# Another order of each engine's work in the steps of an attention stage

### Which function is being tuned?

```python
x = _layernorm(x + _L0_attn_ref(x, ...))          # the Mamba block
x = _layernorm(x + _L0_ffn_ref(x, ...))           # the block below

def _L0_ffn_ref(x, Wqkv, bqkv, Wo, bo, g1, be1, g2, be2, Wg, W1, b1, W2, b2):
    ...
    def _mha(x, Wqkv, bqkv, Wo, bo):
        S, B, _ = x.shape
        hd = D // H                                # 128 // 4
        qkv = x @ Wqkv.T + bqkv
        q, k, v = jnp.split(qkv, 3, axis=-1)
        to_heads = lambda t: t.reshape(S, B, H, hd).transpose(1, 2, 0, 3)
        q, k, v = (to_heads(q), to_heads(k), to_heads(v))
        scores = jnp.einsum('bhqd,bhkd->bhqk', q, k) * (1.0 / np.sqrt(hd))
        att = jax.nn.softmax(scores, axis=-1)
        o = jnp.einsum('bhqk,bhkd->bhqd', att, v)
        o = o.transpose(2, 0, 1, 3).reshape(S, B, D)
        return o @ Wo.T + bo
    ...
        logits = xf @ Wg.T
        idx = jnp.argmax(logits, axis=-1)          # the expert of a token
    ...
    y = _layer_norm(x + _mha(x, Wqkv, bqkv, Wo, bo), g1, be1)
    z = _layer_norm(y + _moe(y, Wg, W1, b1, W2, b2), g2, be2)
    return z
```

### What does the change do?

It acts on the lists of ScalarE, VectorE and TensorE in the attention stage; GpSimd's and the loads stay. On TensorE a step now begins with the scores of pair i; the transposes of x follow, then the output product of pair i - 1, queries and keys of pair i + 1, the transposes of the normalised output (now into pO instead of pB), those of y, the ranks, the projection, the gate logits, the transposes of the probabilities of pair i, and the values of pair i + 1. The copies of the probabilities stand at the end of the step on ScalarE and VectorE, the value copy behind them, and VectorE begins with maximum and subtraction. The number and shape of the instructions stay. The scores now wait for the copies of the previous pair's probabilities out of pS. In the diff below the bodies of parts that only move are cut short.

```diff
+            def qk_copy(i):
+                act.wait_ge(s_qk, i + 1)
+                wait_if(act, s_sc, i, 1, 0)
+                nc.scalar.activation(qT[:], pA[:, 0], ACT.Identity, bias=bqs[:, 0:1], scale=SCALE).then_inc(s_qkc, 1)
+                nc.scalar.activation(kT[:], pA[:, 1], ACT.Identity, bias=bq[:, 1:2]).then_inc(s_qkc, 1)
             x_copy(0)
+            qk_copy(0)
             def step(i, k, q2, first, second, third, fourth):
-                if first:
-                    act.wait_ge(s_qk, i + 1)
...
-                    nc.scalar.activation(kT[:], pA[:, 1], ACT.Identity, bias=bq[:, 1:2]).then_inc(s_qkc, 1)
-                if second:
-                    act.wait_ge(s_pt, i)
-                    wait_if(act, s_o, i, 1, -1)
-                    nc.scalar.copy(prT[:, 0:2], pS[:, 0:2, 1]).then_inc(s_pta, 1)
-                if third:
-                    act.wait_ge(s_yt, i - 1)
-                    wait_if(act, s_l, i, 1, -2)
-                    nc.scalar.copy(yT[:], pB[:, 0:T]).then_inc(s_ytc, 1)
-                if second:
-                    act.wait_ge(s_ot, i)
-                    wait_if(act, s_po, i, 1, -1)
-                    nc.scalar.copy(oT[:], pB[:, 0:T]).then_inc(s_otc, 1)
-                if first and not is_last(i):
+                ahead = first and not is_last(i)
+                if ahead:
                     x_copy(i + 1)
                 if first:
                     act.wait_ge(s_sh, i + 1)
                     wait_if(act, s_pt, i, 1, 0)
                     nc.scalar.activation(pr[:], sh[:], ACT.Exp).then_inc(s_ex, 1)
+                if second:
+                    act.wait_ge(s_ot, i)
+                    wait_if(act, s_po, i, 1, -1)
+                    nc.scalar.copy(oT[:], pO[:, 0:T]).then_inc(s_otc, 1)
+                if third:
+                    act.wait_ge(s_yt, i - 1)
+                    wait_if(act, s_l, i, 1, -2)
+                    nc.scalar.copy(yT[:], pB[:, 0:T]).then_inc(s_ytc, 1)
+                if ahead:
+                    qk_copy(i + 1)
...
+                if first:
+                    act.wait_ge(s_pt, i + 1)
+                    wait_if(act, s_o, i, 1, 0)
+                    nc.scalar.copy(prT[:, 0:2], pS[:, 0:2, 1]).then_inc(s_pta, 1)
...
+            def v_copy(i, k):
+                dve.wait_ge(s_v, i + 1)
+                wait_if(dve, s_o, i, 1, -1)
+                nc.vector.tensor_copy(v[:, k, :, :, 0:HD],
+                                      pV[:, 0:T].rearrange("p (g h d) -> p g h d", g=G, h=NH)).then_inc(s_vc, 1)
+            v_copy(0, 0)
             def step(i, k, q2, first, second, third, fourth):
-                if second:
-                    dve.wait_ge(s_pt, i)
...
-                    nc.vector.tensor_copy(prT[:, 2:4], pS[:, 2:4, 1]).then_inc(s_ptd, 1)
                 if first:
-                    dve.wait_ge(s_v, i + 1)
...
-                    nc.vector.tensor_copy(v[:, k, :, :, 0:HD],
...
+                    dve.wait_ge(s_sc, i + 1)
+                    view = pS[:, :, 0].rearrange("p h (g k) -> p h g k", g=G)
+                    nc.vector.tensor_reduce(mx[:], view, AX.X, ALU.max).then_inc(s_mx, 1)
+                    dve.wait_ge(s_mx, i + 1)
+                    wait_if(dve, s_ex, i, 1, 0)
+                    nc.vector.tensor_tensor(sh[:].rearrange("p h (g k) -> p h g k", g=G), view,
+                                            mx[:].unsqueeze(3).to_broadcast([P, NH, G, P]), ALU.subtract).then_inc(s_sh, 1)
                 if second:
                     dve.wait_ge(s_o, i)
...
-                if first:
-                    dve.wait_ge(s_sc, i + 1)
-                    view = pS[:, :, 0].rearrange("p h (g k) -> p h g k", g=G)
...
-                if third:
-                    dve.wait_ge(s_l, i - 1)
-                    if fourth:
-                        dve.wait_ge(s_rkd, i - 2)
-                    nc.vector.tensor_copy(lg[:, k],
-                                          pV[:, T:T + G * E].rearrange("p (g e) -> p g e", g=G)).then_inc(s_lc, 1)
-                if fourth:
-                    ranks_of(i)
                 if second:
                     dve.wait_ge(s_po, i)
                     dve.wait_ge(s_xb, i)
@@ -1275,6 +1270,19 @@
                         nc.vector.bn_aggr(mv[:, t], st[:, t]).then_inc(s_mv, 1)
                     dve.wait_ge(s_mv, i * G)
                     nc.vector.tensor_scalar(ve[:], mv[:, :, 1], EPS, None, ALU.add).then_inc(s_ve, 1)
+                if third:
+                    dve.wait_ge(s_l, i - 1)
+                    nc.vector.tensor_copy(lg[:, k],
+                                          pV[:, T:T + G * E].rearrange("p (g e) -> p g e", g=G)).then_inc(s_lc, 1)
+                if fourth:
+                    ranks_of(i)
+                if first:
+                    dve.wait_ge(s_pt, i + 1)
+                    wait_if(dve, s_o, i, 1, 0)
+                    nc.vector.tensor_copy(prT[:, 2:4], pS[:, 2:4, 1]).then_inc(s_ptd, 1)
+                    if not is_last(i):
+                        v_copy(i + 1, 1 - k)
+                if second:
                     dve.wait_ge(s_rs, i)
                     wait_if(dve, s_ym, i, 1, -1)
                     for t in range(G):
...
+            def queries_keys(i):
+                pe.wait_ge(s_xtc, i + 1)
+                for j in range(2):
+                    mm = nc.tensor.matmul(pA[:, j], wT[:, j], xT[:], start=True, stop=True)
+                mm.then_inc(s_qk, 1)
+            def values(i):
+                wait_if(pe, s_lc, i, 1, -2)
+                wait_if(pe, s_r4, i, 5, -18)
+                for g in range(G):
+                    mm = nc.tensor.matmul(pV[:, g * P:(g + 1) * P], xT[:, g * P:(g + 1) * P], wT[:, 2], start=True,
+                                          stop=True)
+                mm.then_inc(s_v, 1)
+            def scores(i):
+                pe.wait_ge(s_qkc, 2 * i + 2)
+                wait_if(pe, s_pta, i, 1, 0)
+                wait_if(pe, s_ptd, i, 1, 0)
+                for h in range(NH):
...
+                mm.then_inc(s_sc, 1)
+            def ranks(i, k):
+                pe.wait_ge(s_oh, i + 1)
+                o = [oh[:, k, g] for g in range(G)]
...
+                nc.tensor.matmul(pV[:, RK + 2 * E:RK + 3 * E], onesb[:], o[1], start=False, stop=True).then_inc(s_rkd, 1)
+            queries_keys(0)
+            values(0)
             def step(i, k, q2, first, second, third, fourth):
+                ahead = first and not is_last(i)
                 if first:
-                    pe.wait_ge(s_xtc, i + 1)
...
-                    mm.then_inc(s_qk, 1)
-                if second:
-                    pe.wait_ge(s_ex, i)
...
-                    mm.then_inc(s_pt, 1)
-                if first:
-                    wait_if(pe, s_vc, i, 1, 0)
-                    wait_if(pe, s_lc, i, 1, -2)
...
-                    mm.then_inc(s_v, 1)
+                    scores(i)
+                if ahead:
+                    turn_x(i + 1, 1 - k, q2 + k)
                 if second:
                     pe.wait_ge(s_pta, i)
                     pe.wait_ge(s_ptd, i)
+                    pe.wait_ge(s_vc, i)
                     wait_if(pe, s_out, i, 1, -1)
...
                     mm.then_inc(s_o, 1)
+                if ahead:
+                    queries_keys(i + 1)
+                if second:
+                    pe.wait_ge(s_on, i)
+                    for g in range(G):
+                        mm = nc.tensor.transpose(pO[:, g * P:(g + 1) * P], on[:, g], ident[:])
+                    mm.then_inc(s_ot, 1)
                 if third:
                     pe.wait_ge(s_y, i - 1)
-                    pe.wait_ge(s_otc, i - 1)
                     for g in range(G):
                         mm = nc.tensor.transpose(pB[:, g * P:(g + 1) * P], yq[:, g], ident[:])
                     mm.then_inc(s_yt, 1)
                 if first:
-                    pe.wait_ge(s_qkc, 2 * i + 2)
-                    wait_if(pe, s_sh, i, 1, 0)
-                    for h in range(NH):
-                        nc.tensor.matmul(pS[:, h, 0], identb[:], mask[:].rearrange("p g k -> p (g k)"), start=True,
-                                         stop=False, skip_group_check=True)
...
-                    mm.then_inc(s_sc, 1)
-                if third:
-                    pe.wait_ge(s_ytc, i - 1)
-                    if first:
-                        pe.wait_ge(s_vc, i + 1)
-                    else:
-                        wait_if(pe, s_lc, i, 1, -2)
...
-                    mm.then_inc(s_l, 1)
+                    pe.wait_ge(s_vc, i + 1)
                 if fourth:
-                    pe.wait_ge(s_oh, i - 2)
-                    if first:
-                        pe.wait_ge(s_vc, i + 1)
...
                     wait_if(pe, s_r4, i, 5, -18)
-                    if not third:
-                        pe.wait_ge(s_lc, i - 2)
...
```

(128 more changed lines are left out.)

### What did one profiled run look like?

How to read it: one execution, slowest core, us unless ns; L and a number is a source line. 1 busy time by engine, 2 the same in 40 slices (tenths; PEclk the granted TensorE clock), 3 DMA queues, 4 the chain that set the end, 5 groups by cost and what they waited for, 6 DMA issues and landing times. The chain is left out here.

```text
span 958.8 us, 12722 instructions
## 1 busy us (share of the span) xinstructions
PE 678.9 (71%) x2817; PEld 404.0 (42%) x2817; DVE 713.9 (74%) x1396; ACT 412.4 (43%) x792; POOL 644.4 (67%) x487
## 2 busy tenths in 40 slices
PE   3585887877876958967865784788688871478770
PEld 1231334324324314333332232577577760467670
DVE  5599998898896996996987971266666755187885
ACT  2666572482573563653734431133333320344440
POOL 3689797695894994985985982224444443188886
PEclk9799998998998997988977987587987765699995
DMA  5434353343352432441532401202222215445430
GB/s 151 178 110 138 128 168 120 120 135 132 105 171 88 142 138 83 154 165 64 170 135 87 158 5 33 61 17 59 74 66 66 72 56 161 138 152 182 157 123 12
DMA packets 63774, 107.28 MB, mean 112 GB/s; under 512 B 13080, under 2 KB 37990, under 8 KB 63730
## 3 DMA queue, kind: packets, MB, share of 16 engines
q1 hardware_dynamic: 60338, 99.90, 32.3%
q0 software_dynamic: 2816, 6.37, 1.9%
q10 hardware_dynamic: 576, 0.53, 0.2%
HBM read 85.09 MB, written 11.63 MB: 101 GB/s over the span
## 5 line engine op out<-in xcount | busy, mean ns | idle before, releaser
L345 POOL TENSOR_TENSOR hc<-hb,cR 128x1024 f32<-128x1024 f32 x128 | 298.9, 2357 | 37.3 <-DVE hb L614 35.5
L720 PE MATMUL pY<-hc,ident 128*128 128x512 f32 x512 | 260.5, 644 | 70.9 <-POOL hc L345 69.5
L451 ACT ACTIVATE pA<-delta,aneg 128x512 f32 (+1 forms) x256 | 173.5, 690 | 140.4 <-DVE hb L614 129.2
L720 PEld LDWEIGHTS pY<-hc,ident 128*128 128x128 f32 x512 | 97.4, 201 | 229.3 <-POOL hc L345 130.5
L614 DVE TENSOR_TENSOR_SCAN hb<-pA,bt 128x512 f32<-128x512 f32 x144 | 168.3, 1210 | 13.7 <-DVE bt L604 7.6
L338 POOL TENSOR_TENSOR btp<-dtu,bR 128x1024 f32<-128x1024 f32 x56 | 132.0, 2356 | 54.7 <-ACT dtu L417 54.7
L614 DVE TENSOR_TENSOR_SCAN hb<-pA,btp 128x512 f32<-128x512 f32 x112 | 129.9, 1201 | 5.3 <-ACT pA L451 5.2
L604 DVE TENSOR_TENSOR bt<-pU,bR 128x1024 f32<-128x1024 f32 x72 | 86.9, 1207 | 11.5 <-ACT dtu L417 11.5
L679 PE MATMUL pre<-xnT,wtap 128*128 (+1 forms) x128 | 71.1, 710 | 20.5 <-DVE zs L548 17.3
L1094 POOL DMA_INDIRECT ysort<-a_yst,a_pidx x32 | 32.2, 1008 | 55.0 <-DVE a_pidx L1211 43.8
L679 PEld LDWEIGHTS pre<-xnT,wtap 128*128 128x128 f32 x128 | 28.3, 226 | 61.4 <-issue 59.9
(11 more groups left out here) (202 smaller groups left out, 1170.5 us busy)
## 6 DMA issues: line engine op xcount, KB each, us to landing
bR<-bc_rows SPq DMA_DIRECT2D x64, 512.0 KB, 4.6
cR<-bc_rows SPq DMA_DIRECT2D x64, 512.0 KB, 3.8
m_w1s<-w1x SPq DMA_DIRECT2D x40, 258.0 KB
m_rows<-ysort SPq DMA_DIRECT2D x40, 130.0 KB, 2.1
x_grouped<-x SPq DMA_DIRECT2D x64, 32.0 KB, 1.9
a_xg<-x_grouped SPq DMA_DIRECT2D x16, 128.0 KB, 2.3
w1x<-in_L_ffn_W SPq DMA_DIRECT2D x8, 256.0 KB, 2.9
w<-in_L_ffn_W SPq DMA_DIRECT2D x8, 256.0 KB, 3.1
```

The lines of the kernel that those rows point to most:

```text
L345: nc.gpsimd.tensor_tensor(hc[:, n % HCB], hb[:, n % 4], cR[:, n // 2 % RQ, n % 2].unsqueeze(1).to_broadcast([P, H, L]), ALU.mult).then_inc ...
L451: nc.scalar.activation(pA[:, h], at(delta, i, off=h * L), ACT.Exp, scale=aneg[:, h, n:n + 1]).then_inc(s_a, 1)
L720: mm = nc.tensor.matmul(pY[:, h], ident[:], hc[:, n % HCB, h], start=(n == 0), stop=False)
```

### How fast was the old version?

| | |
|---|---|
| time, median of three | 958.53 us |
| profiled execution | 960.48 us, span 958.8 us |
| TensorE busy over the span | 678.9 us (71%) |
| VectorE busy | 713.9 us (74%) |
| ScalarE busy | 412.4 us (43%) |
| GpSimd busy | 644.4 us (67%) |
| attention stage, first to last copy of the probabilities | 616.3 to 782.3 us |

### Faster or slower?

New time over old: 1.0259, so slower.

The changed kernel takes 983.2 us (982.22 to 984.43, four runs) against 958.61 us: 1.0259 times as long, 95% interval 1.0241 to 1.0276. It is 24.6 us slower, where 946.5 us was forecast.

A forecast was written before the change was run, and what follows sets the result against it. TensorE was taken as the limit, 15 to 17 us busy in 20, with only its idle time and clock able to move. Saving 6.2 + 5.6 = 11.8 us, nothing for the clock, gave 946.5 us, from 935 to 957.

The forecast's parts named there:

- The clock: TensorE's clock in the attention stage, granted at 0.81 to 0.92: nothing added; fewer gaps may raise it, within the range.
- The exponential's wait: TensorE, attention stage: 6.2 us go, as the exponential runs during the output product, queries and keys.
- The wait for the probability copies: TensorE: moves ahead of the scores, 0.38 us left per step, 6 us of 11.6 in sixteen steps; 5.6 us saved.
- The normalised output: VectorE's chain of some 3.1 us is covered by about 4.3 us of TensorE work between scores and that output's transposes.
- The one-hot codes of the experts: VectorE: they come about 1.8 us behind the normalised output, just in time for TensorE's ranks.
- the sum itself: TensorE's waits in the attention stage: 6.2 us for the exponential plus 5.6 us for the probability copies, 11.8 us saved.
- The strongest way to the other side: VectorE delivers normalised output and codes late; TensorE loses 0.5 us in sixteen steps, 966 us; slower by over 0.2%: 0.10.

The follow-up runs named there:

- the counts ahead: Logits copy and running counts ahead of the residual on VectorE, added to the changed kernel with x loads first and probability copy ahead: 948.34 us, 0.9899 of the kernel before.

### Why was the prediction wrong?

**The main cause.** The change puts TensorE's transposes of x right behind the scores, at the head of a step, ahead of the landing of their data. The load of x is issued in SyncE's queue behind a staging copy that waits for scatters, and in every second step behind two loads of expert weights. In the changed kernel's trace TensorE waited 11.5 us for it in mid-stage, up to 2.7 us at a time; in the kernel before it waited for no load there. With the transposes reading tiles that were already on the chip the kernel took 963.4 us instead of 983.2; with the load alone issued first in its queue 962.0 us; with the transposes moved behind the output product 958.4 us, the time of before (958.6). The same reorder of the queue in the kernel before changed nothing (959.2 us). The prediction listed what each moved part waits for on VectorE and ScalarE and never asked for the load; this step failed.

**The clock made the larger part of the loss.** The prediction added nothing for the clock and allowed for one that rises with fewer gaps. It fell, from 0.83 to 0.70 between 624 and 780 us: behind the waits of 1.88, 2.69, 1.82 and 1.86 us TensorE worked at the lower of its two levels, 1.2 GHz, where the sixteen matmuls of the output product take 3.46 us instead of 1.87 us at 2.4 GHz. From 600 us to the writing of the routing table, which ends the stage, TensorE was busy 17.0 us longer, for the same 1136 matmuls, and idle 6.7 us longer; together these are the 23.7 us by which the stage grew. Not each of these waits began a fall. Ahead of three of the four the scores already took 1.24 us, where they take 0.73 us at full clock; only ahead of the wait of 2.69 us was the clock still up. But with the wait for x gone or shortened the clock came back, to 0.79 with tiles on the chip, 0.82 with the load first and 0.85 with the transposes moved, so it is the wait for x that held the mean clock down. The Trainium skill, page "TensorE: Matmul & The Clock Gate", section "HAM oscillation — how this bites in real kernels", tells of a kernel in which the wait for the next tile's DMA brings the clock down in every pass of a loop. Of the four waits the trace agrees at that of 2.69 us alone: there the clock was up ahead of the wait and down behind it.

**What was right.** The exponential's wait was to go: 7.9 us before, 0.6 us after. The wait for the probability copies was to halve: 12.6 to 6.6 us.

**What was nearly right.** The normalised output was to be covered by 4.3 us of TensorE work. At full clock, in the kernel with the load first, that work is 3.0 us and VectorE's chain 3.2 us, so small waits stayed, 2.3 us in six. The one-hot codes of the experts were to come just in time for the ranks. They come 1.7 us behind the normalised output, as forecast, but TensorE is there about 1.1 us earlier: its waits for them grew from 6.4 to 9.5 us over the stage. The running counts of tokens per expert, which TensorE's values wait for, weren't in the sum; they cost 7.5 us.

**The step that failed a second time: the sum itself.** It added up waits of TensorE as if each microsecond taken away shortened the step. In none of the kernels that were run was TensorE idle for less than the 49.1 us of the kernel before. Four of them:

| from 600 us to the routing table | length | TensorE busy | TensorE idle |
|---|---|---|---|
| before | 208.4 us | 159.3 us | 49.1 us |
| changed | 232.1 us | 176.3 us | 55.8 us |
| changed, load of x issued first | 210.6 us | 159.1 us | 51.5 us |
| the same, probability copy ahead of the staging copy | 193.1 us | 140.3 us | 52.8 us |

With the load of x issued first the wait for the exponential was 0.6 us and that for the copies 7.8 us, yet TensorE was idle 2.4 us more than before: 12.7 us before the ranks for the codes (6.4 in the kernel before) and 9.4 us before the values for the counts (none before) stood in their place, and the kernel was 3.5 us slower than the old order. At full clock its steps were bound by a ring through four engines. The maximum and subtraction now stand ahead of the routing on VectorE, so the scatters start later; ScalarE's staging copy waited 35.5 us for them in eleven steps, against 4.6 us in ten in the kernel before, and the copy of the probabilities, which the next scores need, stood behind it. Such steps took 10.8 to 11.1 us, where a step of the kernel before took 10.7 us (ScalarE's probability copies at 681.82 and 692.54). Taking away the waits for the running counts (9.4 us) brought the kernel with the load first from 962.0 to 961.2 us only, and moving the ranks besides gave 965.6 us: each time a wait came back before the scores. Setting the probability copy ahead of the staging copy on ScalarE, which doesn't need it, gave 944.6 us, 1.4% or 13.7 us under the kernel before, with full-clock steps of 10.2 to 10.3 us.

**The forecast number was met elsewhere, and by coincidence.** That kernel is close to the forecast of 946.5 us, but not by the forecast's way. Its TensorE is idle 3.7 us more than before; what it gains is 19.0 us of busy time, by a clock of 0.91 instead of 0.83 between 624 and 780 us, a term that the prediction had put at nothing.

**The strongest way to the other side**, as the prediction had it, was VectorE late by 0.5 us in each step, 966 us. It isn't what made 983 us, but without the wait for x the kernel stood at 962 to 963 us, not far from it. The waits for VectorE by themselves don't decide the time, though: the fastest kernel has 16.3 us of them for the codes and 14.0 us for the counts. They are where a TensorE that has less to wait for elsewhere waits.

**Open.** The kernel with the changed order and only the probability copy ahead, without the load first, wasn't run, so how the two causes share the load's lateness isn't known: the staging copy in SyncE's queue hangs on the same scatters. Why the clock stays up once the ring is open isn't shown, so how much of the 17.4 us between 962.0 and 944.6 us is the ring's own is known only for the steps at full clock, some 0.6 us each. Why the counts ahead cost 3.7 us with the ring open is only argued: they push back residual and probability copy on VectorE, which is busy 15.6 us in 20.

### What carries over to other kernels?

When a part of an engine's list moves forward, list the producers of all its inputs, the loads too, and read from the queue's own rows when those are issued and behind what. Before adding up waits of the busiest engine, follow one step round until it comes back to itself, through every engine and every in-order list; a wait that is removed inside a longer ring comes back under another name. Compare the engine's busy and idle time before and after, not the list of its waits: the gain or the loss can lie mostly in the clock. An instruction that waits long for a transfer belongs behind what the next step needs.

### What did the runs show of the hardware?

In the changed kernel the wait that ended at 690.27 was followed by a stretch at the lower clock, 0.50 from 692 to 700 us. But a wait of that length isn't needed. In the kernel with the load of x issued first TensorE had the clock in full from 640 us on and waited for nothing longer than 1.38 us, and still the clock fell at the scores, to 0.50 from 660 to 672 us:

```profile
656.20 0.71 PE L1368 MATMUL a_pV<-a_wT,a_xT 128*128 128x128 f32 x4 [0.91 <-DVE tokens_so_far L1201]
658.29 0.64 PE L1377 MATMUL a_pS<-a_mask,a_identb 128*128 128x256 bf16 x4 [1.38 <-ACT a_prT L1158]
658.86 1.24 PE L1383 MATMUL a_pS<-a_kT,a_qT 32*128 32x128 f32 x16
```

Nor do short waits always bring a fall. The kernel with the probability copy ahead waited 4.9 us for the counts and 4.4 us for the codes between 680 and 720 us, in eight waits of 1.3 us at most, and was granted the clock in full. No run varied the length or the spacing of a wait alone, so what decides isn't shown here.
